# One scan over a whole bank, transposed sums, and state copies on ScalarE in a graph and state-space kernel

## The diff under test

The two scans of a slot become one over 512 columns, with 0.0 as the starting value. delta's first column is overwritten with 1e23 once h0 and du have been made from it, so the decay is zero there; h0 = exp(delta[0] * a) * state is added by GpSimd to the first column of each half of bx, two slots at a time. ScalarE copies the state out of the bank before it writes new decays into it. The sums take pr as the stationary operand and the identity as the moving one, in transpose mode, one 128-column block at a time; ScalarE copies the transposed y to SBUF and TensorE turns it back. rstd stays in PSUM.

```diff
-SUM_HOLD = (2, 1)
+SUM_HOLD = (3, 2, 1)
...
-    w = sum(2 - is_halved(j % SLOTS) for j in SUM_ROWS[i])
-    w += 4 * (AT_OUT <= i < AT_OUT + 4)
+    w = 0.5 * sum(2 - is_halved(j % SLOTS) for j in SUM_ROWS[i])
+    w += 4 * (AT_OUT <= i < AT_OUT + 4) + 0.5 * (i % PAIRS == AT_YBACK)
...
 # GpSimd, unit
-                    pool.wait_ge(scan_done, count(s, h, 2 * SLOTS, 2 * (i - BX_RING + 1)))
+                    pool.wait_ge(scan_done, count(s, h, SLOTS, i - BX_RING + 1))
...
-                                   ALU.mult).then_inc(bx_done, 1)
+                                   ALU.mult).then_inc(bx_raw, 1)
+                if i % 2 == 1:
+                    if i % (2 * PAIRS) == 1:
+                        pool.wait_ge(h0_done, count(s, h, E // 2, d // 2 + 1))
+                    pool.wait_ge(bx_raw, count(s, h, SLOTS, i + 1))
+                    k = i % BX_RING
+                    heads = bx[:, k - 1:k + 1, :].rearrange("p s (a t) -> p s a t", a=2)[:, :, :, 0]
+                    pool.tensor_tensor(heads, heads, h0[:, d, 2 * np_ - 2:2 * np_ + 2].rearrange("p (s a) -> p s a", a=2),
+                                       ALU.add).then_inc(bx_done, 2)
...
 # GpSimd, softplus
+                if step == 6:
...
+                    pool.tensor_tensor(h0[:, 2 * g:2 * g + 2, :], h0[:, 2 * g:2 * g + 2, :], state[:, 2 * g:2 * g + 2, :],
+                                       ALU.mult).then_inc(h0_done, 1)
 # ScalarE, exps
+                    act.wait_ge(pr_done, count(s, h, SLOTS, i - HX_RING + 1))
+                    dl, nl = divmod((i - HX_RING) % SLOTS, PAIRS)
+                    last = hx_bank[i % HX_RING][:, :].rearrange("p (a t) -> p a t", a=2)[:, :, T - 1]
+                    act.activation(state[:, dl, 2 * nl:2 * nl + 2], last, ACT.Copy).then_inc(st_done, 1)
                     act.wait_ge(st_done, count(s, h, SLOTS, i - HX_RING + 1))
...
+            def cut_off(s, h, g, step):
+
+                if step == 5:
+                    act.wait_ge(sp_pool, count(s, h, E, 2 * g + 1))
+                    for d in (2 * g, 2 * g + 1):
+                        act.activation(h0[:, d, :], a_neg[:, d * NS:(d + 1) * NS], ACT.Exp,
+                                       scale=delta[:, d, 0:1]).then_inc(h0_decay, 1)
+                if step == 6:
...
+                    act.activation(delta[:, 2 * g:2 * g + 2, 0], cut[:, :], ACT.Copy).then_inc(cut_done, 1)
+
+            def copy_y(s, h, d):
...
+                act.activation(ysb[:, :], y_bank[:, 0:T], ACT.Copy).then_inc(y_copied, 1)
...
 # VectorE
-            def unit_scan(s, h, i, a):
...
-                dve.tensor_tensor_scan(hx, hx, bx[:, i % BX_RING, a * T:(a + 1) * T], state[:, d, n:n + 1],
-                                       ALU.mult, ALU.add).then_inc(scan_done, 1)
+            def unit_scan(s, h, i):
+
+                hx = hx_bank[i % HX_RING][:, :]
+                dve.tensor_tensor_scan(hx, hx, bx[:, i % BX_RING, :], 0.0, ALU.mult, ALU.add).then_inc(scan_done, 1)
...
-                dve.tensor_copy(state[:, d, 2 * np_:2 * np_ + 2], last).then_inc(st_done, 1)
...
-                    r = rstd[:, :].unsqueeze(1).to_broadcast([P, FH, T])
+                    r = m_bank[G_VAR % 2][:, 0:T].unsqueeze(1).to_broadcast([P, FH, T])
...
 # TensorE, sums
-                    ins = pe.matmul(y_bank[:, 0:T], ident[:, :], pr[:, i % PR_RING, a * T:(a + 1) * T],
-                                    start=(np_ == 0 and a == 0), stop=(np_ == PAIRS - 1 and a == parts - 1))
+                    for b in range(T // P):
+                        ins = pe.matmul(y_bank[:, b * P:(b + 1) * P], pr[:, i % PR_RING, a * T + b * P:a * T + (b + 1) * P],
+                                        ident[:, :], is_transpose=True, start=(np_ == 0 and a == 0 and b == 0),
+                                        stop=(np_ == PAIRS - 1 and a == parts - 1), skip_group_check=True)
...
+            def turn_back(s, h, d):
+
+                pe.wait_ge(y_copied, count(s, h, E, d + 1))
+                for b in range(T // P):
+                    ins = pe.transpose(y_bank[:, T + b * P:T + (b + 1) * P], ysb[:, b * P:(b + 1) * P], ident[:, :])
+                ins.then_inc(y_back, 1)
```

More of the change, by code:

```diff
@@ L31 @@
 HX_RING = 4
+CUT = 1e23
+LEAST_A = 1e-20
 BX_RING = 8
@@ L60 @@
 SUM_LAG = 4
-SUM_HOLD = (2, 1)
+SUM_HOLD = (3, 2, 1)
 HALVE_LAG = 3
-AT_GATE = SUM_LAG + 1
-AT_OUT = AT_GATE + 1
+AT_YCOPY = SUM_LAG
+AT_YBACK = AT_YCOPY + 1
+AT_GATE = AT_YBACK + 1
+AT_OUT = AT_GATE + 2
 AT_STORE = AT_OUT + 5
@@ L186, in graph_mamba_program @@
         xc = sb("xc", [P, FH, T])
-        rstd = sb("rstd", [P, T])
         u = sb("u", [P, 2, E, T])
@@ L193, in graph_mamba_program @@
         y2 = sb("y2", [P, E, T])
+        ysb = sb("ysb", [P, T])
         xd = sb("xd", [P, T])
@@ L203, in graph_mamba_program @@
         state = sb("state", [P, E, NS])
+        h0 = sb("h0", [P, E, NS])
+        cut = sb("cut", [P, 2])
+        least = sb("least", [P, 1])
         wc = sb("wc", [P, FH, 2 * DI])
@@ L282, in graph_mamba_program @@
         exp_done = sem("exp_done")
+        bx_raw = sem("bx_raw")
         bx_done = sem("bx_done")
+        h0_decay = sem("h0_decay")
+        h0_done = sem("h0_done")
+        cut_done = sem("cut_done")
         scan_done = sem("scan_done")
@@ L289, in graph_mamba_program @@
         sum_done = sem("sum_done")
+        y_copied = sem("y_copied")
+        y_back = sem("y_back")
         y_skip = sem("y_skip")
@@ L402, in _ @@
             pool.memset(one[:, :], 1.0).then_inc(consts_set, 1)
+            pool.memset(cut[:, :], CUT).then_inc(consts_set, 1)
+            pool.memset(least[:, :], -LEAST_A).then_inc(consts_set, 1)
             pool.memset(ones[:, :], 1.0 / F).then_inc(consts_set, 1)
@@ L405, in _ @@
             pool.memset(uraw[:, :, 0:HIST], 0.0).then_inc(st_zero, 1)
-            pool.wait_ge(consts_set, 3)
+            pool.wait_ge(consts_set, 5)
             pool.wait_ge(w_small, SP_SMALL)
@@ L464, in softplus @@
                                        ALU.mult).then_inc(sp_pool, 1)
+                if step == 6:
+                    pool.wait_ge(h0_decay, count(s, h, E, 2 * g + 2))
+                    if not (isinstance(s, int) and s == 0 and h == 0):
+                        pool.wait_ge(st_done, count(s, h, SLOTS, (2 * g + 2) * PAIRS - SLOTS))
+                    else:
+                        pool.wait_ge(st_zero, 2)
+                    pool.tensor_tensor(h0[:, 2 * g:2 * g + 2, :], h0[:, 2 * g:2 * g + 2, :], state[:, 2 * g:2 * g + 2, :],
+                                       ALU.mult).then_inc(h0_done, 1)
             def chunk(s, h, following=True):
@@ L501, in _ @@
             act.wait_ge(a_set, 1)
-            act.activation(a_neg[:, :], a_neg[:, :], ACT.Identity, scale=-1.0).then_inc(a_set, 1)
-            act.wait_ge(consts_set, 3)
+            act.wait_ge(consts_set, 5)
+            act.activation(a_neg[:, :], a_neg[:, :], ACT.Identity, bias=least[:, :], scale=-1.0).then_inc(a_set, 1)
             def rstd_tok(q, t):
@@ L548, in exps @@
                 if i % (2 * PAIRS) == 0:
-                    act.wait_ge(sp_pool, count(s, h, E, 2 * (d // 2) + 1))
+                    act.wait_ge(cut_done, count(s, h, E // 2, d // 2 + 1))
                 if not (isinstance(s, int) and count(s, h, SLOTS, i) < HX_RING):
+                    act.wait_ge(pr_done, count(s, h, SLOTS, i - HX_RING + 1))
+                    dl, nl = divmod((i - HX_RING) % SLOTS, PAIRS)
+                    last = hx_bank[i % HX_RING][:, :].rearrange("p (a t) -> p a t", a=2)[:, :, T - 1]
+                    act.activation(state[:, dl, 2 * nl:2 * nl + 2], last, ACT.Copy).then_inc(st_done, 1)
                     act.wait_ge(st_done, count(s, h, SLOTS, i - HX_RING + 1))
@@ L577, in pieces @@
                     act.wait_ge(p_mm, count(s, h, GROUPS, G_VAR + 1))
-                    act.activation(rstd[:, :], m_bank[G_VAR % 2][:, 0:T], ACT.Ln, bias=eps[:, :]).then_inc(ln_log, 1)
+                    var = m_bank[G_VAR % 2][:, 0:T]
+                    act.activation(var, var, ACT.Ln, bias=eps[:, :]).then_inc(ln_log, 1)
                     act.wait_ge(ln_log, count(s, h, 1, 1))
-                    act.activation(rstd[:, :], rstd[:, :], ACT.Exp, scale=-0.5).then_inc(ln_rstd, 1)
+                    act.activation(var, var, ACT.Exp, scale=-0.5).then_inc(ln_rstd, 1)
                 for g in range(E // 2):
@@ L628, in pieces @@
                 for g in range(E // 2 - 1):
+                    cut_off(s, h, g, i - AT_DT - 3 * g)
                     softplus(s, h, g, i - AT_DT - 3 * g)
@@ L654, in softplus @@
                     act.activation(spl[:, :], spa[:, :], ACT.Ln, bias=1.0).then_inc(sp_act, 1)
+            def cut_off(s, h, g, step):
[5 more added lines that the diff above has]
+                if step == 6:
+                    act.wait_ge(h0_decay, count(s, h, E, 2 * g + 2))
+                    act.wait_ge(sp_pool, count(s, h, E, 2 * g + 2))
```

(58 more changed lines are left out.)

## What the kernel has to compute

```python
def gnn(inp, adj, weight, bias):
    return adj @ (inp @ weight) + bias            # adj is 8192 x 8192

def step(h, ins):                                 # 1024 channels x 16 states
    d_t, B_t, C_t, u_t = ins
    dA = exp(d_t[..., None] * A)
    h = dA * h + (d_t * u_t)[..., None] * B_t[:, None, :]
    return h, einsum('bds,bs->bd', h, C_t)
...
y = scan(step) + u * Dp
y = y * silu(z)
...
x = x + gnn(layernorm(x), adj, ...)
x = x + ffn(layernorm(x))     # fc1, in-projection, convolution, scan, out-projection, fc2
```

## Where the time went without the edit

| | us |
|---|---|
| median of 3 runs | 5000.67 |
| the profiled execution, its time / its span | 5004.56 / 5002.7 |
| TensorE busy | 4696.1 (94%) |
| VectorE busy | 4672.9 (93%) |
| GpSimd busy | 4002.0 (80%) |
| ScalarE busy | 3085.0 (62%) |
| of VectorE: state copies (L791), 2048 of 142 ns | 291.1 |
| of VectorE: xc times rstd (L825), 32 of 3932 ns | 125.8 |
| of GpSimd: inputs bx (L429), 2048 of 1282 ns | 2616.9 |

### Profiler output for the unedited kernel

One profiled execution on the slowest core, in us unless ns is written; L12 is line 12 of the kernel. 1 busy time (PEld: TensorE's weight loads), 2 busy tenths in 40 slices (PEclk: granted clock), 3 DMA queues, 4 the chain that ended last, 5 costly groups with the idle time before them and its releaser, 6 DMA issues.

```text
span 5002.7 us, 87637 instructions
## 1 busy us (share of the span) xinstructions
PE 4696.1 (94%) x21440; PEld 3961.9 (79%) x21440; DVE 4672.9 (93%) x9360; ACT 3085.0 (62%) x6704; POOL 4002.0 (80%) x3945
## 2 busy tenths in 40 slices
PE   7989999999999999999999999999999999999974
PEld 5878888887888888787888878888887888888753
DVE  5049999999999999999999999999999999999998
ACT  2056666666666666666666666666666666666663
POOL 1048888888888888888888888888888888888887
PEclk9899999999999999999999999999999999999987
DMA  5543333344333334433333343333344333334200
GB/s 221 170 137 117 113 121 108 109 131 140 114 114 118 109 115 131 133 117 115 119 107 118 131 132 112 121 114 111 115 135 131 111 119 113 107 120 140 87 1 5
DMA packets 311111, 585.83 MB, mean 117 GB/s; under 512 B 34736, under 2 KB 34992, under 8 KB 309968
## 3 DMA queue, kind: packets, MB, share of 16 engines
q1 hardware_dynamic: 310480, 578.99, 35.4%
HBM read 562.08 MB, written 16.78 MB: 116 GB/s over the span
## 4 chain that ended last, share of the span: by engine, by line
PE 64%; DVE 18%; issue 11%; ACT 4%; POOL 2%; DVEq 1%; DMA 1%; SPq 0%; ACTq 0%; POOLq 0%
PE g L974 24%; PE y L993 15%; PE m L1048 9%; DVE pr L789 7%; PE m L1073 7%; DVE hx L779 6%; PE m L1064 3%; DVE xc L825 3%; PE m L1087 2%; PE m L1102 2%; ACT u L610 1%; PE m L1004 1%; POOL bx L429 1%; ACT L608 1%; DVE state L791 1%
## 5 line engine op out<-in xcount | busy, mean ns | idle before, releaser
L779 DVE TENSOR_TENSOR_SCAN hx<-hx,state,bx 128x256 f32<-128x256 f32 x4096 | 2894.6, 738 | 63.7 <-ACT hx L555 36.2
L429 POOL TENSOR_TENSOR bx<-du,bc 128x512 f32<-128x512 f32 x2048 | 2616.9, 1282 | 145.6 <-ACT bc L663 86.2
L555 ACT ACTIVATE hx<-delta,a_neg 128x256 f32<-128x256 f32 x4096 | 1773.9, 468 | 1498.2 <-DVE state L791 1470.6
L974 PE MATMUL g<-adj_sb,sup_sb 128*128 128x256 f32 x8192 | 1935.4, 381 | 2.8 <-DMA sup_sb<-support 1.7
L974 PEld LDWEIGHTS g<-adj_sb,sup_sb 128*128 128x128 f32 x8192 | 1556.1, 191 | 226.6 <-issue 11.3
L993 PE MATMUL y<-pr,ident 128*128 128x256 f32 x5184 | 1377.4, 392 | 100.7 <-DVE y L804 86.9
L789 DVE TENSOR_TENSOR pr<-hx,bc 128x512 f32<-128x512 f32 x2048 | 1370.0, 669 | 0.0
L437 POOL TENSOR_TENSOR pr<-pr 128x256 f32<-128x256 f32 x1504 | 1109.7, 738 | 203.7 <-DVE pr L789 203.2
L993 PEld LDWEIGHTS y<-pr,ident 128*128 128x128 f32 x5184 | 986.7, 196 | 285.5 <-POOL pr L437 69.8
L1073 PE MATMUL m<-xc,wc 128*128 128x256 f32 x2048 | 489.3, 382 | 26.1 <-DVE xc L825 26.1
L1048 PE MATMUL m<-uraw,taps 128*128 128x256 f32 x2048 | 463.4, 378 | 0.0
(11 more groups left out here) (87 smaller groups left out, 2820.0 us busy)
## 6 DMA issues: line engine op xcount, KB each, us to landing
adj_sb<-adj_g SPq DMA_DIRECT2D x1024, 256.0 KB, 2.7
sup_sb<-support SPq DMA_DIRECT2D x1024, 256.0 KB, 3.1
delta<-x_tok SPq DMA_DIRECT2D x16, 512.0 KB, 3.8
support<-y SPq DMA_DIRECT2D x16, 512.0 KB, 2.9
xin<-x_fm SPq DMA_DIRECT2D x32, 256.0 KB, 2.6
out<-ob SPq DMA_DIRECT2D x32, 256.0 KB, 2.0
bc<-w_in_t SPq DMA_DIRECT2D x2, 2048.0 KB, 12.2
bx<-w_out SPq DMA_DIRECT2D x2, 1024.0 KB, 9.7
```

Of the source, the lines that this page charges most:

```text
L429: pool.tensor_tensor(bx[:, i % BX_RING, :].rearrange("p (a t) -> p a t", a=2), v, bc[:, 0, np_, :].rearrange("p (a t) -> p a t", a=2), ALU ...
L555: ins = act.activation(hx_bank[i % HX_RING][:, a * T:(a + 1) * T], delta[:, d, :], ACT.Exp, scale=a_neg[:, n:n + 1])
L779: dve.tensor_tensor_scan(hx, hx, bx[:, i % BX_RING, a * T:(a + 1) * T], state[:, d, n:n + 1], ALU.mult, ALU.add).then_inc(scan_done, 1)
L974: ins = pe.matmul(g_bank[:, f * T:(f + 1) * T], sup_sb[:, r % RING, kt % KL * F + f * P:kt % KL * F + (f + 1) * P], adj_sb[:, r % RING, kt ...
```

## Expected

GpSimd was taken to set the pace at about 4.3 ms; 4310 us of its work, 290 us idle before the first chunk and at the end, and 200 us of waits gave 4800 us, between 4670 and 4940 us.

## On the chip

Change in run time: +4.1%.

The changed kernel took 5205.89 us (median of 4 runs, 5197.71 to 5209.22) against 5000.88 us: the ratio is 1.0406, with a 95% interval of 1.0391 to 1.0422. It is slower, and outside the predicted range.

The account below looks back on a forecast made before the run.

Parts of the forecast that it names:

- VectorE's savings: VectorE: one 1.25 us scan for two saves 400 us or more, state copies 291.1 us, xc times rstd below 1 us; ends near 3.9 ms.
- TensorE was put near 4.1 ms: TensorE's total: 5184 transposes at most 0.7 ms in place of 1377.4 us, turning back adds 512 transposes; ends near 4.1 ms.
- Its sums: TensorE's sums as transposes: 0.14 us each at most, 5184 of them at most 0.7 ms in place of 1377.4 us.
- GpSimd's additions: On GpSimd, 1024 additions to four elements, estimated 0.3 us each with the wait for bx to drain, 0.3 ms in all.
- becomes the engine that sets the pace: GpSimd, 4002 us before plus 0.3 ms of additions, comes to about 4.3 ms and sets the pace.
- 200 us for waits: GpSimd's waits on ScalarE and VectorE in the softplus stretch: 200 us left of some 700 us idle inside the chunks.
- The strongest way to the other side: Additions cost 0.6 us, ScalarE's copies hold slots up, GpSimd needs 4.6 ms: slower, about 5150 us; chance of slower 0.10.

## Review

### Why the prediction was wrong

The forecast was 4800 us (4670 to 4940), the result 5205.89 us, 4.1% slower than before.

**The main cause is the order on VectorE.** The change also moved the step of a slot that takes up the newest results of other engines (the skip, which adds u times D to y, or the first softplus step) from behind the first scan and the product to the head of the slot. VectorE works in order, so while that step's input is missing, a scan and a product with all their inputs ready stand behind it. With this step put behind the scan and the product, and nothing else changed, the kernel takes 4866.93 us in place of 5205.89 us, which is within the forecast range. Having the step first costs 110 us in the kernel before (5116.39 beside 5006.59 us) and 270 us under the new scan with the old sums (5179.94 against 4909.86 us). In every pair only this order differs.

**Why it costs three times as much in the changed kernel.** This part is argued from the traces; no run parts it. The faster scan brings VectorE to the step earlier: a slot without such steps fell from 1.95 to 1.72 us, while TensorE's order puts y behind some microseconds of projections and convolution (at one skip VectorE waited 4.48 us for that). In the kernel before, VectorE was busy 2949.6 us of 3000 and arrived late enough to find nearly everything ready. In the changed kernel it was busy 2496.4 us of 3000; its work fell by 11% (4672.9 to 4146.7 us), its idle time rose from 329.8 to 1048.5 us.

**What the steps of the prediction were worth:**

- VectorE's savings were right in kind: one scan of 512 columns took 1219 ns (estimated 1.25 us), the state copies left, and xc times rstd fell from 3932 to 688 ns. Its total came to 4146.7 us, not the 3.9 ms named: the slot without such steps shrank by 0.23 us, 2048 times 471 us, where the durations promised 0.37 (two times 0.738 plus 0.142 less 1.25). The instructions overlap at their ends: a copy of 0.14 us began 0.06 us before the next instruction, so most of it had cost nothing.
- TensorE was put near 4.1 ms and came to 4405.7 us. Its sums were priced at no more than 0.7 ms and showed 848.6 us, with a mean of 296 ns for a transpose; the adjacency products, which the forecast left as they were, rose from 1935.4 to 2026.1 us. In a row the transposes were no dearer than priced: 16 began at 1207.18 us and the next group at 1208.95 us, 0.11 us each; most come two or four at a time, and there the whole length of the last one counts. The Trainium skill, "TensorE: Matmul & The Clock Gate", Part 4, gives some 275 ns for a 128x128 transpose in bf16 within a kernel: the 296 ns of one instruction here, in float32, lie near it, and it says nothing of the 0.11 us from one to the next.
- GpSimd's additions were priced at 0.3 us with their drain, 0.3 ms in all: 216.4 us busy and 147.2 us ahead of them, 0.36 us each, near enough. But GpSimd, which by the forecast "becomes the engine that sets the pace", did not set it in the changed kernel: it was busy 81% of the span. With the waiting step put later and the same additions it is the busiest engine, as forecast (from 1000 to 4000 us 2758.9 us, TensorE 2730.4, VectorE 2705.7).
- The step that broke the forecast was the last term of its sum, "200 us for waits". The sum was 4310 us for GpSimd's work and the additions' drain, 290 us of idle time before the first chunk and at the end, and these 200 us. The first term held: GpSimd was busy 4188.5 us, and 147.2 us stood ahead of the additions, 4336 us together. The rest of its idle time was 860 us (5195.2 - 4188.5 - 147.2) in place of 490; with the waiting step put later it was 517 us (4868.0 - 4203.7 - 147.3). So the term was some 370 us too small, because VectorE, whose results GpSimd and ScalarE wait for, was held up at the head of its slots. The forecast left out what VectorE itself would wait for. The trace of before held the warning: the waiting steps had little slack, the time for which an input lies ready before it is taken. In the chunk from 1100 us on, two of the softplus steps began 0.03 and 0.10 us after ScalarE had finished their input, and five of the eight skips 0.65 to 2.2 us after their sums; a step asked for 1.4 us sooner must wait wherever its slack is less. The moved line was in the diff and was not weighed.
- The strongest way to the other side was named at 5150 us. That this lies near the result is luck: its reasons were additions of 0.6 us and state copies on ScalarE that hold the slots up. The additions took 0.36 us, and with both still in it the kernel with the waiting step later takes 4866.93 us.

What stays open: how the 339 us divide between skip and softplus, and what the 282 us of waits in 3000 that remain with the step later (115.4 us for ScalarE's decays, 111.1 us for y) would give. How much the round trip of y adds in the changed kernel is open too: with VectorE's wait for it taken off and the step still first the kernel took 5051.07 us, but its skip and gate, with other operands, grew by 201 us of work. Round trip and sums taken back together, the step still first, gave 5179.94 us, so the round trip is not the main cause.

### What to carry to other kernels

When an engine works in order, place a step that waits on others behind all work of its slot that is ready, and before making that engine faster look up how long each input had been ready when it was taken: slack of a microsecond is gone when the slots get 12% shorter or the step moves up by one scan. A sum of busy times with a guess for waits does not see a change of order; the trace of before gives the slack of each hand-over, and that predicted the cost of the move in the old kernel (120 us forecast, 110 us measured). The Trainium skill, "Perfetto Trace Analysis", Optimization Strategy, says to find the gaps, see what they wait for and make those dependencies start sooner or complete faster; here a third way paid most, asking later.

### What was not expected of the hardware

**Operands in SBUF beside a busy GpSimd.** The skip took 485 ns with y in PSUM and 1005 ns with both tensors in SBUF, the gate 410 and 677 ns, xc times rstd 3932 ns with rstd in SBUF and 688 ns with it in PSUM, all with GpSimd busy 80 to 84% of the span. The kernel before shows the same instruction with and without GpSimd's work beside it (start us, duration us; the last line is GpSimd):

```profile
243.09 0.69 DVE L825 TENSOR_TENSOR xc<-xc,rstd 128x512 f32<-128x512 f32 x1 [3.29 <-ACT rstd L580]
...
358.71 4.51 DVE L825 TENSOR_TENSOR xc<-xc,rstd 128x512 f32<-128x512 f32 x1
...
361.39 1.28 POOL L429 TENSOR_TENSOR bx<-du,bc 128x512 f32<-128x512 f32 x1
```

At 243.09 us GpSimd stood idle (256.6 us without work until 278.46 us), and the multiplication with both tensors in SBUF took 0.69 us. At 358.71 us GpSimd went from one instruction to the next until 362.67 us, and the multiplication ended 0.55 us after that. So for this instruction the price came with GpSimd's work beside it, and not with SBUF by itself; for the skip and the gate no run parts the two. The Trainium skill, "SBUF — State Buffer", SBUF: two separate sides, says that a VectorE operation with two SBUF inputs and a GpSimd operation that reads SBUF lock each other out of a shared port pair, each for its whole instruction; the 0.69 and 4.51 us agree with that. That move of rstd alone was worth about 0.1 ms of VectorE's time (32 times 3.2 us).

**TensorE's clock after waits.** The mean granted clock was 0.941 in the changed kernel, 0.976 before. At one place of the changed kernel TensorE had waited 2.40 us for ScalarE's copy of y, run two transposes and begun the adjacency products, when the clock fell to 1.2 GHz (0.50) for 3.4 us; the ten matmul instructions took 4.01 us, ten such just before 2.33 us. The timeline of TensorE there:

```profile
1262.35 2.33 PE L1027 MATMUL g<-adj_sb,sup_sb 128*128 128x256 f32 x10
1267.08 0.44 PE L1056 MATMUL y<-ident,ysb 128*128 128x128 f32 x2 [2.40 <-ACT ysb L710]
1267.35 4.01 PE L1027 MATMUL g<-adj_sb,sup_sb 128*128 128x256 f32 x10
```

and the windows (us, busy us of PE, PEld, DVE, ACT, POOL with their counts, granted clock, share of the DMA engines, GB/s):

```profile
1262.00:1267.60 5.60, 3.20 (x18) 2.50 (x17) 3.78 (x7) 1.94 (x7) 5.31 (x9) 1.00 0.13 49
1267.60:1271.00 3.40, 3.40 (x10) 2.65 (x9) 3.40 (x5) 2.96 (x8) 3.26 (x5) 0.50 0.44 153
1271.00:1280.00 9.00, 9.00 (x49) 7.95 (x48) 8.81 (x12) 5.20 (x16) 8.71 (x12) 1.00 0.65 211
```

From 1000 to 4000 us the granted clock was 0.99 in the kernel before, 0.96 in the changed one and 0.97 with the step later. It does not explain the result: with the step later the mean clock was 0.948, little above the changed kernel's 0.941, and the kernel 339 us faster, and with the step first in the kernel before it was 0.975, as before the move, and the kernel 110 us slower.
